# Two token orders within a tile of 128: runs of 8 elements in the scores' moving operand and in the written attention result

## What was changed

The x rows of a tile are loaded so that token 8 r + k of the tile lies at partition 16 k + r (before: token = partition). The evictions of the K projection read PSUM in the order i, r, k and write contiguously, so k lies in memory as head, r, k. The scores read k at runs of 8 elements; q is read as before, at a stride of 16. The eviction of the attention result writes aT in the natural token order, in runs of 8 elements where it wrote single elements at a stride of 16.

```diff
+def x_tile(x_own, t):
+    return x_own[t * 128:(t + 1) * 128, :].rearrange("(r k) f -> k r f", r=16)
...
-            e.dma_start(out=xrow[0][:], in_=x_own[0:128, :]).then_inc(s_x[0], 16)
+            e.dma_start(out=xrow[0][:], in_=x_tile(x_own, 0)).then_inc(s_x[0], 16)
...
                     e.dma_start(out=xrow[t % 2][:],
-                                in_=x_own[(t + 2) * 128:(t + 3) * 128, :]).then_inc(
-                        s_x[t % 2], 16)
+                                in_=x_tile(x_own, t + 2)).then_inc(s_x[t % 2], 16)
...
                     q3 = qt[a].ap().rearrange("p (c r) -> p r c", r=16)
-                    k3 = kt[a].ap().rearrange("p (c r) -> p r c", r=16)
+                    k4 = kt[a].ap().rearrange("p (h r k) -> p r h k", h=H, r=16)
                     for j in range(4):
                         r = (n % 4) * 4 + j
                         ins = e.matmul(bank(2 + n % 2)[:, j * 128:(j + 1) * 128],
-                                       q3[:, r, :], k3[:, r, :],
+                                       q3[:, r, :], k4[:, r, :, :],
                                        start=False, stop=(j == 3))
...
+                elif w < 8:
+                    out = stg[u % 3].ap().rearrange("d (i j r k) -> d i j r k", i=4, j=4,
+                                                    r=16)[:, :, j, :, :]
+                    e.activation(out, bank(4 + n % 4).rearrange("d (i k r) -> d i r k", i=4,
+                                                                r=16),
+                                 AF.Copy).then_inc(s_pev, 1)
                 else:
                     out = stg[u % 3].ap().rearrange("d (i j s) -> d i j s", i=4, j=4)[:, :, j, :]
                     e.activation(out, bank(4 + n % 4).rearrange("d (i s) -> d i s", i=4),
-                                 AF.Copy,
-                                 scale=INV_SQRT_HD if w >= 8 else 1.0).then_inc(s_pev, 1)
+                                 AF.Copy, scale=INV_SQRT_HD).then_inc(s_pev, 1)
...
                     e.activation(
                         aT[(q // 4) % 2].ap().rearrange(
-                            "p (c r) -> p r c", r=16)[:, (q % 4) * 4:(q % 4) * 4 + 4, :],
-                        bank(5).rearrange("p (g c) -> p g c", g=4),
+                            "p (h r k) -> p r h k", h=H,
+                            r=16)[:, (q % 4) * 4:(q % 4) * 4 + 4, :, :],
+                        bank(5).rearrange("p (g h k) -> p g h k", g=4, h=H),
                         AF.Copy).then_inc(s_oev, 1)
```

More of the change, by code:

```diff
@@ L239, in _ @@
         def _(e):
-            e.dma_start(out=xrow[0][:], in_=x_own[0:128, :]).then_inc(s_x[0], 16)
+            e.dma_start(out=xrow[0][:], in_=x_tile(x_own, 0)).then_inc(s_x[0], 16)
             e.dma_start(out=ident[:], in_=ident_bf).then_inc(s_ident, 16)
-            e.dma_start(out=xrow[1][:], in_=x_own[128:256, :]).then_inc(s_x[1], 16)
+            e.dma_start(out=xrow[1][:], in_=x_tile(x_own, 1)).then_inc(s_x[1], 16)
             e.dma_start(out=mask[:], in_=mask_bf).then_inc(s_mask, 16)
```

## What the kernel has to compute

```python
def attn(x, wq, wk, wv, wo, inv_freq):     # x: 1 x 16384 x 2048, H = 16 heads of 128
    q, k, v = ((x @ w.T).reshape(b, s, H, HD) for w in (wq, wk, wv))
    q, k = apply_rope(q, inv_freq), apply_rope(k, inv_freq)
    scores = einsum('bshd,bstd->bsht', q, k) / sqrt(HD)   # among the heads of one token
    attn = einsum('bsht,bstd->bshd', softmax(scores), v).reshape(b, s, HIDDEN)
    return attn @ wo.T

x = x + attn(layernorm(x), ...)
x = x + ffn(layernorm(x), ...)   # silu(h @ Wg.T) * (h @ Wu.T) @ Wd.T, inner size 8192, 8-bit weights
```

## The kernel as it stood

| what | before |
|---|---|
| time, median of 3 runs (lowest to highest) | 3789.33 us (3787.12 to 3789.52) |
| the profiled execution: its own time / span of its slowest core | 3789.89 / 3788.3 us |
| spans of all cores | 3777.6 to 3788.3 us |
| busy: TensorE matmul / ScalarE / VectorE | 97% / 35% / 26% of the span |
| share of TensorE in the chain that ended last | 96% |
| attention stage, about 740 to 1128 us: TensorE busy / ScalarE busy | 357.08 / 284.56 us of 388 |
| DMA, mean over the span | 103 GB/s |

### Its profile

The page is one execution under the profiler, slowest core; times in us unless marked ns, Lnnn a source line. Parts: engine busy times, 40 slices in busy tenths (PEclk is TensorE's granted clock), DMA queues, the critical chain, the costliest instruction groups (busy, mean ns, idle before and its releaser), DMA issues.

```text
span 3788.3 us, 46313 instructions; the slowest of 8 cores (3777.6 to 3788.3 us)
## 1 busy us (share of the span) xinstructions
PE 3693.3 (97%) x17545; PEld 1716.1 (45%) x17728; DVE 992.8 (26%) x1313; ACT 1340.6 (35%) x1538; POOL 34.2 (1%) x68
## 2 busy tenths in 40 slices
PE   6999999999999999999999999999999999999998
PEld 3444444455544444444444444444444444444444
DVE  3200000155542222222222222222222222222222
ACT  3411111377863333322333332233333223333322
POOL 0000000000000000000000000000000000000000
PEclk9999999899999999999999999999999999999999
DMA  7655433435432222333222233222223332222232
GB/s 175 140 97 103 92 82 83 139 137 195 181 140 84 78 74 77 125 120 95 89 78 73 78 113 120 96 89 78 73 78 113 120 96 89 78 73 78 80 120 91
DMA packets 170040, 390.21 MB, mean 103 GB/s; under 512 B 46688, under 2 KB 63200, under 8 KB 163552
## 3 DMA queue, kind: packets, MB, share of 16 engines
q1 hardware_dynamic: 147552, 311.74, 25.8%
q0 software_dynamic: 9216, 33.56, 5.4%
q10 hardware_dynamic: 13056, 41.95, 2.9%
HBM read 353.63 MB, written 67.11 MB: 111 GB/s over the span
## 4 chain that ended last, share of the span: by engine, by line
PE 96%; ACT 2%; DMA 1%; issue 1%; POOL 0%; DVE 0%; DVEq 0%; ACTq 0%; POOLq 0%
PE ps L637 23%; PE ps L629 23%; PE ps L660 23%; PE ps L527 17%; PE ps L600 6%; DMA pw<-wv_t 1%; ACT aT L756 1%; PE ps L577 1%; PE ps L557 0%; PE ps L611 0%; PE ps L538 0%; PE ps L572 0%; PE ps L587 0%; ACT pf L767 0%; ACT xn L680 0%
## 5 line engine op out<-in xcount | busy, mean ns | idle before, releaser
L637 PE MATMUL ps<-x2b,wgu 128*128 128x512 bf16 x4096 | 925.8, 379 | 0.0
L629 PE MATMUL ps<-x2b,wgu 128*128 128x512 bf16 x4096 | 925.8, 379 | 0.0
L660 PE MATMUL ps<-wdb,h 128*128 128x512 bf16 x4012 | 879.6, 379 | 4.4
L637 PEld LDWEIGHTS ps<-x2b,wgu 128*128 128x128 bf16 x4096 | 400.9, 98 | 483.2
L660 PEld LDWEIGHTS ps<-wdb,h 128*128 128x128 bf16 x4096 | 400.8, 98 | 483.3
L629 PEld LDWEIGHTS ps<-x2b,wgu 128*128 128x128 bf16 x4096 | 400.6, 98 | 483.1
L793 ACT ACTIVATE sg<-ps,gsc 128x512 f32<-128x512 f32 x256 | 175.8, 687 | 1127.2 <-PE ps L629 1127.2
L490 DVE SCALAR_TENSOR_TENSOR h<-ps,usc,sg 128x512 bf16<-128x512 f32 x256 | 192.4, 752 | 1257.3 <-PE ps L637 1245.3
L738 ACT ACTIVATE wgu<-gu 128x2048 bf16<-128x2048 uint8 x256 | 486.2, 1899 | 0.0
L745 ACT ACTIVATE wdb<-wd 128x2048 bf16<-128x2048 uint8 x128 | 244.2, 1910 | 628.6 <-PE ps L660 605.5
L527 PE MATMUL ps<-xnT,pw 128*128 128x512 bf16 x2007 | 440.0, 379 | 2.2
(11 more groups left out here) (44 smaller groups left out, 874.5 us busy)
## 6 DMA issues: line engine op xcount, KB each, us to landing
gu<-gu_t SPq DMA_DIRECT2D x256, 512.0 KB, 3.9
wd<-wd_t SPq DMA_DIRECT2D x256, 256.0 KB, 2.7
xrow<-x_own SPq DMA_DIRECT2D x16, 1024.0 KB, 5.7
xr<-x_own SPq DMA_DIRECT2D x16, 1024.0 KB, 5.0
y_sc<-xr ACTq DMA_DIRECT2D x16, 1024.0 KB, 4.4
y1b<-y_sc SPq DMA_DIRECT2D x16, 1024.0 KB, 5.2
out_rows<-ot ACTq DMA_DIRECT2D x16, 1024.0 KB, 4.4
pw<-wv_t POOLq DMA_DIRECT2D x16, 512.0 KB, 19.3
```

The costliest lines, as they stand in the source:

```text
L629: ins = e.matmul(bank(banks[n % 2]), wgu[n % 2][:, c * 128:(c + 1) * 128], x3[:, :, c, :], start=(c == 0), stop=(c == 15))
L637: ins = e.matmul(bank(banks[2 + n % 2]), wgu[n % 2][:, 2048 + c * 128:2048 + (c + 1) * 128], x3[:, :, c, :], start=(c == 0), stop=(c == 15))
L660: ins = e.matmul(bank(banks[tt]), h[:, ic * 512 + tt * 128:ic * 512 + (tt + 1) * 128], wdb[w % 3][:, cc * 512:(cc + 1) * 512], start=(ic = ...
```

## Measured

Run time went down by 0.93%.

The changed kernel takes 3753.19 us in the median of four runs, against 3789.07 us for the kernel before, run beside it. The ratio is 0.9907, with a 95% interval of 0.9893 to 0.9920: faster by 0.9%, some 36 us, and not by the 63 us that were forecast. (Here and later, runs in which the cores of a die ran at a lower clock are left out of the ratios, though not out of the medians.)

The account below looks back on a forecast made before the run. TensorE was taken to bound the attention stage (388 us), with added work off the path. Scores 30, wait for aT 23 and clock 10 sum to 63 us saved from 3789: 3726 us, range 3700 to 3750; faster 0.94.

Parts of the forecast that it names:

- the scores: Attention stage: four scores per step, slowed likeliest by strided moving k; 0.4 to 0.5 us per step saved, some 30 us (0 to 45).
- the clock: Attention stage: granted clock 0.91 in many 20 us stretches, 1.00 in feed-forward; with holes gone, 10 us back (0 to 20).
- The x rows come permuted in the same 8 KB pieces: Loads of x: among the added work claimed to be off the path; no time counted for it in the 63 us sum.
- the slower side: Permuted x loads on fewer DMA engines, K evictions 1 us over 3.46 us in 64 groups: near 3830 us; slower 0.03.
- The wait for the eviction to aT: Attention, before L600: eviction falls from 2.37 to 0.6-0.8 us, so 23 of 25.9 us of TensorE's waiting go.
- K's evictions reading PSUM at a stride: K projection: even at 2.4 us they fit under a group's 3.46 us, and ScalarE idles 322.8 us there.

## Afterwards

### Why the prediction was wrong

The kernel became 0.9% faster and the forecast was 1.7% (3726 us, at the latest 3750): the direction was right and the size was not. The main cause: the attention stage gained 72.6 us, and the permuted load of x took 34 us of that back in the stage before it. With the x rows in natural order and all else as changed the kernel took 3718.16 us, which lies in the forecast's range, though not by its terms alone: the scores and the clock each gave some 10 to 14 us more than forecast, and 9 us went to waits that it didn't have.

1. **"The x rows come permuted in the same 8 KB pieces", so off the path. This step failed.** The pieces are the same, but the outermost dimension of the load went from 128 rows to 8, and only eight packets ran at a time: the busy share of the 16 DMA engines stayed near 0.5. In the middle of the stage a load then took 12.1 to 12.5 us where it had landed in about 6. Each of the two x buffers needs such a load and 6.2 us of LayerNorm before it is free again, so two tiles took 18.6 us, more than the 15.6 us in which TensorE projects two tiles to V; and the first projection matmul, behind the first two loads, moved from 26.7 to 41.2 us. Shown from both sides: with the natural order put back the kernel took those 3718.16 us, and with the permuted load alone in the kernel before it took 3823.53 us against 3789. With another permutation of the rows that has 16 outermost, all else as changed, it took 3719.81 us. The packets were about as long in both permutations (551 and 596 ns in the median), with 8 and 16 in flight. They were longer than the 309 ns of the natural load, and how much of the 34 us needs that too isn't shown. The prediction did name fewer DMA engines as a risk, but gave it no price: its sum for the slower side, 3789 + 64 - 23, had no term for the load. A rough price could have been had from the trace before: twice the 6 us, with half the engines, and 6.2 us of LayerNorm are 18.2 us (estimate) for a buffer that has 15.6.

2. **Scores, 30 us forecast, 44 measured.** The mechanism was right. The term was set below the full gain because the stationary q keeps its stride of 16. That stride costs next to nothing: four scores now need 0.25 us, the four products with V, of the same size, 0.22 us. With the new K order alone the kernel took 3750.88 us, and the scores' busy time fell from 71.2 to 27.7 us. The Trainium skill, in "SBUF — State Buffer", section "Door 1: The DMA port swizzle (why [64,N] ≈ [32,N])", says that SBUF has lines of 16 bytes, and that each access which crosses to a new line pays. For the moving operand and for ScalarE's writes the traces agree: 0.235 us a matmul at a stride of 32 bytes and 0.062 us in runs of 16 bytes, 2.37 us an eviction and 0.59 us. For the stationary operand they show a longer weight load (147 ns against 98 ns) and at most 0.03 us more for four matmuls.

3. **The wait for the eviction to aT, 23 us forecast, 17 to 21 measured.** Right: idle time before the output projection went from 22.3 to 4.9 us on one core (from 25.9 us on another), and 2.5 us came from the wait before the products with V. With the new K order the old eviction held TensorE up for longer, 35.5 us, and the eviction's new order then took the kernel from 3750.88 to 3718.16 us (both with x rows in natural order).

4. **The clock, 10 us forecast from holes that go; 19.7 us came.** In the kernel before, the lower level (1.2 GHz) came right behind the holes: in 11 of 14 tiles the fifteen matmuls behind one took 4.88 to 5.08 us instead of 3.40. But with the K order alone, the eviction still at its stride, the holes grew to 2.2 us, the same fifteen matmuls took 3.40 us behind all eight holes between 770 and 920 us, and the mean matmul of the output projection fell from 405 to 385 ns; it is 381 ns with the holes gone too. So the fast scores alone brought back most of it, which the forecast didn't count on. Whether shorter holes beside slow scores would have given the 10 us, no run shows.

5. **K's evictions reading PSUM at a stride, off the path.** Right, with more room than was needed: 597 ns for them, and 597 ns for the contiguous ones.

6. One cost was not foreseen: a single wait of 8.6 us for the load of a V tile, in a stage whose DMA share rose from 0.47 to 0.58. It comes with the fast scores: on cores 0, 1, 4 and 5 of all six kernels that have them such waits took 1.9 to 10.8 us, and in the two kernels with slow scores there were none. What would shorten it, no run shows.

### What to carry to other kernels

A rearranged load is priced by its outermost dimension as well as by its bytes and packet size: count how many packets that dimension lets run at a time, add to the load's time the time until its buffer is free again, and set the sum against the time that the consumer gives each buffer (18.6 us against 15.6 us here, with two buffers). When operands are strided, look first at the moving operand of TensorE and at the written side of an eviction; here runs of 16 bytes took a 128x128 matmul from 0.235 to 0.062 us and an eviction from 2.37 to 0.59 us. The permuted rows in eight loads of 16 rows each, which gives the same result, took 3727 us, so that most of what the change won is kept. One load with 16 outermost took 3720 us, but with a permutation that doesn't fit this kernel's scores; the permutation that does, written with 16 outermost, was not run.

### What the runs showed of the hardware

- The stationary operand's stride of 32 bytes shows in its weight loads (147 ns against 98 ns) and hardly in the pace of the matmuls (four in 0.25 us, against 0.22 us for the products with V). The moving operand's stride cost nearly a factor of four (0.94 us for four).
- ScalarE read PSUM at a stride of 64 bytes as fast as contiguously, 597 ns for 512 columns, while writing SBUF at a stride of 32 bytes took 2.37 us, and in runs of 16 bytes 0.59 us.
- TensorE's granted clock fell to its lower level behind holes of 1.5 to 1.7 us with the slow scores, in 11 of 14 tiles, and behind none of eight holes of 2.2 to 2.4 us with the fast ones. From 830 to 880 us it was 0.93 with PE busy for 46.7 of 50 us, and 1.00 with PE busy for 43.2: busy time in the profile was no guide to it.
- Packets of 8 KB took 309 ns in the median in the one natural load, and 551 to 880 ns in every other form, with natural rows in eight DMAs the longest. What lengthens them stays open.
